# Running sums of two graph passes: one store per eight units into a staging area

**Trace summary.** The page is one execution under the profiler, slowest core; times in us unless marked ns, Lnnn a source line. Parts: engine busy times, 40 slices in busy tenths (PEclk is TensorE's granted clock), DMA queues, the critical chain, the costliest instruction groups (busy, mean ns, idle before and its releaser), DMA issues. The chain is left out here.

```text
span 8781.1 us, 108951 instructions
## 1 busy us (share of the span) xinstructions
PE 5658.1 (64%) x20075; PEld 3536.2 (40%) x20075; DVE 5280.7 (60%) x11331; ACT 3278.3 (37%) x10998; POOL 4461.8 (51%) x4375
## 2 busy tenths in 40 slices
PE   4647788888885445577777747745656554555565
PEld 4524344444443312344444425633434442344443
DVE  7659488888886536688888846623444442333332
ACT  1224566666663234587877734400000000000000
POOL 4030355555652320676777732246665655666664
PEclk9978899999996567798989978966777776677776
DMA  7132677777775522667766751223333352333334
GB/s 237 29 76 94 209 240 234 241 236 235 245 235 170 187 66 93 200 238 235 242 235 238 227 140 61 67 79 101 111 115 110 113 108 82 100 108 112 112 112 86
DMA packets 485564, 1352.16 MB, mean 154 GB/s; under 512 B 131335, under 2 KB 225547, under 8 KB 484586
## 3 DMA queue, kind: packets, MB, share of 16 engines
q0 software_dynamic: 237920, 837.96, 32.9%
q1 hardware_dynamic: 204668, 441.41, 14.9%
q10 hardware_dynamic: 42668, 69.51, 2.5%
HBM read 1133.35 MB, written 546.45 MB: 191 GB/s over the span
## 5 line engine op out<-in xcount | busy, mean ns | idle before, releaser
L1188 POOL DMA_INDIRECT rows_e<-bundle,unit_src x1856 | 1770.5, 954 | 1180.6 <-issue 492.8
L1209 PE MATMUL acc_e<-rows_e,hot_e 128*128 128x256 f32 x3712 | 1288.1, 499 | 1081.1 <-DVE sums_e L1218 495.5
L965 POOL DMA_INDIRECT rows_e<-table,unit_src x928 | 1142.8, 1231 | 796.6 <-POOLq L238 354.5
L795 PE MATMUL acc_e<-rows_e,hot_e 128*128 128x512 f32 (+1 forms) x3712 | 1356.4, 516 | 182.3 <-issue 119.4
L606 POOL DMA_INDIRECT rows_e<-table,unit_src x928 | 1004.2, 1082 | 904.3 <-PE acc_e L795 496.1
L1209 PEld LDWEIGHTS acc_e<-rows_e,hot_e 128*128 128x128 f32 x3712 | 858.1, 249 | 1479.6 <-issue 1098.0
L784 ACT ACTIVATE rows_e<-rows_e 128x64 f32<-128x64 f32 x4640 | 1126.0, 340 | 1.9
L1218 DVE SCALAR_TENSOR_TENSOR sums_e<-sums_e,unit_keep,acc_e 128x256 f32<-128x256 f32 x928 | 444.4, 479 | 1125.4 <-remote 561.1
L795 PEld LDWEIGHTS acc_e<-rows_e,hot_e 128*128 128x128 f32 x3712 | 703.0, 197 | 761.6 <-issue 650.8
L1051 ACT ACTIVATE rows_e<-rows_e 128x64 f32<-128x64 f32 x3712 | 929.5, 337 | 38.2 <-issue 30.7
L2344 ACT ACTIVATE turned_f<-turn_f 128x512 f32<-128x512 f32 x98 | 58.6, 598 | 2298.1 <-DMA given_f<-bundle 1378.5
(11 more groups left out here) (437 smaller groups left out, 8672.6 us busy)
## 6 DMA issues: line engine op xcount, KB each, us to landing
bc<-bc_rows SPq DMA_DIRECT2D x226, 896.0 KB
summed<-sums_e SPq DMA_DIRECT2D x464, 390.0 KB
bundle<-sums_e SPq DMA_DIRECT2D x928, 128.0 KB
summed<-sums_e SPq DMA_DIRECT2D x464, 130.5 KB
given_f<-bundle ACTq DMA_DIRECT2D x98, 384.0 KB
rows_e<-table,unit_src POOLq DMA_INDIRECT x1856
rows_e<-bundle,unit_src POOLq DMA_INDIRECT x1856
summed<-zeros POOLq DMA_DIRECT2D x50, 390.0 KB, 17.9
```

Source lines behind the costliest of these rows:

```text
L795: mm = pe.matmul(self.acc[:, v % 2, a0:a1], self.hot[:, v % self.SUMS, e, :], self.rows[:, v, e, a0:a1], start=(e == 0), stop=(e == 1))
L965: pool.indirect_dma_start(self.rows[:, v, e, :], None, self.tab, bass.IndirectOffsetOnAxis(unit_src[:, u, e:e + 1], 0)).then_inc(self.land ...
L1188: pool.indirect_dma_start(self.rows[:, v, e, :], None, self.tab, bass.IndirectOffsetOnAxis(unit_src[:, u, e:e + 1], 0)).then_inc(self.land ...
L1209: mm = pe.matmul(self.acc[:, v % 2, 0:D], self.hot[:, v % self.SUMS, e, :], self.rows[:, v, e, :], start=(e == 0), stop=(e == 1))
```

**Old kernel.**

| | us |
|---|---|
| median of 3 runs | 8795.73 |
| lowest, highest | 8774.65, 8798.34 |
| the profiled execution's own time | 8783.11 |
| its span in the profile | 8781.1 |
| first and last running sum of the two passes | 5794.4, 8749.7 |

**Computes.**

```python
# L2
ego_emb = embeddings @ W1.T + b1
messages = edge_val[:, None] * embeddings[edge_src]
neighbor_emb = jax.ops.segment_sum(messages, edge_dst, num_segments=embeddings.shape[0])
interaction_emb = neighbor_emb * embeddings
side_emb = (neighbor_emb + interaction_emb) @ W2.T + b2
out = ego_emb + side_emb
out = jnp.where(out >= 0, out, LEAKY_SLOPE * out)
norm = jnp.sqrt(jnp.sum(out * out, axis=1, keepdims=True))
return out / jnp.maximum(norm, EPS)
# L3
self_term = x @ W
msg = x @ M
agg = jax.ops.segment_sum(msg[edge_src], edge_dst, num_segments=x.shape[0])
return jax.nn.relu(self_term + agg)
```

**Modification.** The running sums get 16 buffers (two halves of eight). After every eighth unit one transfer of 1 MB stores a half into a staging area in memory, `[128, 465, 256]`, one entry per unit. Nothing is stored by block any more: a block's load takes `h` and `x` from a bundle that is now two parts wide, and the sum, in a transfer of its own, from the staging entry of the block's last unit (`ends`, computed once in the planning stage; for a block without units the last, zeroed entry). The one-hots keep eight buffers. Clearing the sums of the bundles beforehand (98 zero-fills by GpSimd) is gone, and the count of steps reserved for a block in e2 is 70 in place of 50.

```diff
-                for v in range(self.SUMS):
-                    sp.sem_inc(self.stored[v], 16)
+                for h in range(2):
+                    sp.sem_inc(self.staged[h], 16)
...
                 dve.wait_ge(self.s_pe, u + RING + 1)
-                dve.wait_ge(self.stored[at_], 16 * (2 * i + v // self.SUMS + 1))
+                if v % UB == 0:
+                    dve.wait_ge(self.staged[v // UB], 16 * (i + 1))
                 dve.wait_ge(self.s_sum, u + 2)
...
             def store_sums(self, i, v):
-                u = i * RING + v
-                block = sp.value_load(unit_block[0:1, ds(u, 1)], min_val=0, max_val=SKIP)
+
+                if v % UB < UB - 1:
+                    return
+                u, half = i * RING + v, v // UB
                 sp.wait_ge(self.s_sum, u + 3)
-                sp.dma_start(self.bundle[:, 0:D][ds(block * P, P), :], self.sums[:, v % self.SUMS, :],
-                             cond=(block < SKIP)).then_inc(self.stored[v % self.SUMS], 16)
+                sp.dma_start(stage[:, ds(u - UB + 1, UB), :], self.sums[:, half * UB:(half + 1) * UB, :]).then_inc(self.staged[half], 16)
...
                 if steps:
-                    for b in range(self.SUMS):
-                        act.wait_ge(self.stored[b], 16 * (2 * i + half))
+                    for h in range(2):
+                        act.wait_ge(self.staged[h], 16 * (i + max(half, 1 - h)))
                         act.sem_inc(act_passed, 1)
...
-                for b in bundles:
-                    for t in range(T):
-                        yield pool.dma_start(b[t * P:(t + 1) * P, 0:D], zeros[:, 0:D]).then_inc(emptied, 16)
...
+            yield chain.apart((dve, lambda: dve.tensor_scalar(none[:, :], cols[:, 0:1], 0.0, None, ALU.is_equal)),
+                              (dve, lambda: dve.tensor_scalar(ends_f[:, :], begins[:, 1:2], -1.0, float(UNITS + 1), ALU.mult, ALU.add)))
+            yield chain.step(dve, lambda: dve.tensor_tensor(none[:, :], none[:, :], ends_f[:, :], ALU.mult))
+            yield chain.step(dve, lambda: dve.scalar_tensor_tensor(ends_f[:, :], begins[:, 1:2], -1.0, none[:, :], ALU.add, ALU.add))
...
+            def load_block(ch, j, bundle):
+
+                block, end = block_of(j), block_of(j, ends, UNITS)
+                return ch.move(lambda e: e.dma_start(given[:, 1:3, :].rearrange("p k d -> p (k d)"), bundle[ds(block * P, P), :]),
+                               lambda e: e.dma_start(s3, stage[:, ds(end, 1), :].rearrange("p o d -> p (o d)")))
```

More of the change, by code:

```diff
@@ L210, in graph_stack_kernel @@
         h_dram = scratch("h_dram", [ROWS, D])
-        bundles = [scratch(f"bundle{k}", [(SKIP + 1) * P, 3 * D]) for k in range(2)]
+        bundles = [scratch(f"bundle{k}", [ROWS, 2 * D]) for k in range(2)]
+        stage = scratch("stage", [P, UNITS + 1, D])
         x_dram = scratch("x_dram", [NP, D])
@@ L257, in graph_stack_kernel @@
         order_low = sb("order_low", [1, T], I32)
+        ends = sb("ends", [1, T], I32)
         start_i = sb("start_i", [P, NC], I32)
@@ L297, in graph_stack_kernel @@
             for b in bundles:
-                copies.append(lambda b=b: sp.dma_start(b[NP:ROWS, :], zeros[:, 0:3 * D]))
+                copies.append(lambda b=b: sp.dma_start(b[NP:ROWS, :], zeros[:, 0:2 * D]))
+            copies.append(lambda: sp.dma_start(stage[:, UNITS, :], zeros[:, 0:D]))
             for c in range(2):
@@ L1158, in graph_stack_kernel @@
             ROUNDS = UNITS // RING
-            SUMS = 8
+            SUMS, HOTS = RING, 8
             COLLECT, STORE = 2, 3
@@ L1165, in __init__ @@
                 self.weighted, self.bundle = weighted, bundle
-                self.tab = at(bundle, 0, [[D, 3 * ROWS], [1, D]])
+                self.tab = at(bundle, 0, [[D, 2 * ROWS], [1, D]])
                 self.rows = lsb(f"rows_{name}", [P, RING, 2, D])
-                self.hot = lsb(f"hot_{name}", [P, self.SUMS, 2, P])
+                self.hot = lsb(f"hot_{name}", [P, self.HOTS, 2, P])
                 self.sums = lsb(f"sums_{name}", [P, self.SUMS, D])
@@ L1171, in __init__ @@
                 self.landed = [sem(f"landed_{name}{v}") for v in range(RING // 2)]
-                self.stored = [sem(f"stored_{name}{v}") for v in range(self.SUMS)]
+                self.staged = [sem(f"staged_{name}{h}") for h in range(2)]
                 self.s_hot, self.s_pe, self.s_sum = (sem(f"{n}_{name}") for n in ("hot", "pe", "sum"))
@@ L1193, in one_hot @@
                 u = i * RING + v
-                dve.wait_ge(self.s_pe, u + RING - self.SUMS + 1)
+                dve.wait_ge(self.s_pe, u + RING - self.HOTS + 1)
                 for e in range(2):
@@ L1197, in one_hot @@
                     if self.weighted:
-                        last = dve.tensor_scalar(self.hot[:, v % self.SUMS, e, :], iota[:, :], rel, w, ALU.is_equal, ALU.mult)
+                        last = dve.tensor_scalar(self.hot[:, v % self.HOTS, e, :], iota[:, :], rel, w, ALU.is_equal, ALU.mult)
                     else:
-                        last = dve.tensor_scalar(self.hot[:, v % self.SUMS, e, :], iota[:, :], rel, None, ALU.is_equal)
+                        last = dve.tensor_scalar(self.hot[:, v % self.HOTS, e, :], iota[:, :], rel, None, ALU.is_equal)
                 last.then_inc(self.s_hot, 1)
@@ L1208, in sum_rows @@
                 for e in range(2):
-                    mm = pe.matmul(self.acc[:, v % 2, 0:D], self.hot[:, v % self.SUMS, e, :], self.rows[:, v, e, :],
+                    mm = pe.matmul(self.acc[:, v % 2, 0:D], self.hot[:, v % self.HOTS, e, :], self.rows[:, v, e, :],
                                    start=(e == 0), stop=(e == 1))
@@ L1291, in run @@
                     self.store_sums(n - 1, v)
-                for v in range(self.SUMS):
-                    act.wait_ge(self.stored[v], 16 * (UNITS // self.SUMS + 1))
+                for h in range(2):
+                    act.wait_ge(self.staged[h], 16 * (self.ROUNDS + 1))
                 for j in range(2 * n - self.AFTER, T + 1):
@@ L1367, in count_beside @@
                     targets.products(n, n % 2)
-                    for _ in range(2):
-                        next(clearing, None)
+                    next(clearing, None)
                     yield
@@ L1423, in plan_units @@
             begins = lsb("begins", [P, 2])
+            ends_f, none = lsb("ends_f", [P, 1]), lsb("none", [P, 1])
             place = lsb("place", [P, 1])
@@ L1504, in plan_units @@
             yield chain.step(pe, lambda: pe.matmul(small[0:1, 256:256 + T], lane[0:T, 0:1], pair[0:T, 0, :], start=True, stop=True))
+            yield chain.step(pe, lambda: pe.matmul(small[0:1, 320:320 + T], ends_f[0:T, 0:1], pair[0:T, 0, :], start=True, stop=True))
             yield chain.step(pe, lambda: pe.matmul(row_ps[:, :], named[0:T, :], past[0:T, :], start=True, stop=True))
@@ L1508, in plan_units @@
             yield chain.step(dve, lambda: dve.tensor_copy(order[:, :], small[0:1, 256:256 + T]))
+            yield chain.step(dve, lambda: dve.tensor_copy(ends[:, :], small[0:1, 320:320 + T]))
             yield chain.step(dve, lambda: dve.tensor_scalar(order_low[:, :], small[0:1, 256:256 + T], float(T - 2), None, ALU.min))
@@ L1732, in graph_stack_kernel @@
                 pass
-            pool.wait_ge(emptied, 16 * (3 * T + 1))
+            pool.wait_ge(emptied, 16 * (T + 1))
             for k in range(2):
@@ L2303, in merge @@
                 yield ch.step(dve, lambda: dve.tensor_tensor(a3, a3, l3, ALU.add))
-                yield ch.move(lambda e: e.dma_start(blk(bundles[0][:, 2 * D:3 * D]), a3))
+                yield ch.move(lambda e: e.dma_start(blk(bundles[0][:, D:2 * D]), a3))
                 yield from layer_norm(ch, a3, l3, st, relu=True)
-                yield ch.move(lambda e: e.dma_start(blk(bundles[0][:, D:2 * D]), l3))
+                yield ch.move(lambda e: e.dma_start(blk(bundles[0][:, 0:D]), l3))
             in_lanes(lanes, merge, 8)
@@ L2332, in graph_stack_kernel @@
             chain.step(dve, lambda: dve.tensor_tensor(b1[:, :], b1[:, :], b2[:, :], ALU.add))
-            chain.step(dve, lambda: dve.tensor_scalar(unit_src[:, :, :], unit_src[:, :, :], 3, 1, ALU.mult, ALU.add))
+            chain.step(dve, lambda: dve.tensor_scalar(unit_src[:, :, :], unit_src[:, :, :], 1, None, ALU.logical_shift_left))
             for e in (sp, pool, pe, dve, act):
@@ L2348, in interact @@
             def interact(ch, j):
-                block = block_of(j)
-                yield ch.move(lambda e: e.dma_start(given[:, :, :].rearrange("p k d -> p (k d)"), bundles[0][ds(block * P, P), :]))
+                yield load_block(ch, j, bundles[0])
                 yield ch.step(dve, lambda: dve.scalar_tensor_tensor(s3, h3, 1.0, s3, ALU.add, ALU.mult))
@@ L2374, in renew @@
                 block = block_of(j)
-                yield ch.move(lambda e: e.dma_start(bundles[1][:, D:3 * D][ds(block * P, P), :],
```

(6 more changed lines are left out.)

**After the run.** New time over old: 1.0077, so slower.

The changed kernel took 8854.56 us (median of 9 runs, 8839.56 to 8868.56); the kernel before, in runs of the same sessions, 8787.77 us. The ratio is 1.0077, with a 95% interval of 1.0065 to 1.0088: about 67 us slower.

The account below looks back on a forecast made before the run. The sync queue's stores were taken to bound the two passes, with GpSimd's gathers next; of up to 690 us, about 390 us was taken, small terms being about 10 us each way, giving 8405 us, range 8260 to 8640.

Parts of the forecast that it names:

- The sync queue is nearly full, 2.97 us per store: Two passes: the sync engine's 928 conditional stores take 2.97 us each, close to a unit's whole period of about 3.18 us.
- The remote waits of VectorE are stores landing: Before the running sum: 561.1 us of VectorE idle time ending "remote" was read as stores landing and freeing buffers.
- The bytes stay the same: Stores of the passes: unchanged bytes, transfers of one partition eight times longer, a 1 MB store landing within its half's eight units.
- Next comes GpSimd, up to 690 us to win: Both passes: gathers at 2.44 us per unit, 2263 us, bound next; up to 690 us back, about 390 us taken.
- Small terms cancel: 98 fewer early zero-fills give perhaps 10 us; short planning steps and a second load per block cost about 10 us.
- The strongest way to the other side: Passes: 1 MB stores delay gathers and block loads, landing too late; 3 us per eight units, about 9140 us; slower 0.06.

**Why the prediction was wrong.**

**The main cause.** The stores that the change bundles were not on the path. With all 928 of them taken out of the kernel before, it ran at 0.9996 of its time (0.998 to 1.0012). The two passes wait on their gathers, on GpSimd's own 2.51 us per unit and on products that come late while gathers run: with one gather per unit in place of two, the changed kernel fell from 8854.56 to 7822.87 us, while with one product per unit in place of two and both gathers it stayed at 8812.47 us (one run each). The change leaves the gathers alone, so it had nothing to give. Its cost is for a good part in its additions: the planning steps and the second load per block together made the kernel before slower by a factor of 1.0056 (1.0032 to 1.0079), where the whole change measured 1.0077 (1.0065 to 1.0088). Of the loss, about 25 us lie ahead of the passes, by the average start of the passes in the traces with and without the change's planning and fills; most of the rest lies in the second pass, and its cause is open.

**"The sync queue is nearly full, 2.97 us per store": this step failed.** It took the span of the passes (2955 us), subtracted the queue's named waits for sums (203.2 us), and called the rest work. But a profile's list of waits is not complete, and its complement is not busy time: with the stores taken out of the kernel before, the list named 1582.0 of 2942.0 us, though the queue then had no store to issue. The trace of the kernel before had a row that says so, the sync queue's issue of the store (shortest, median and longest in ns):

```profile
L1225 SPq DMA_DIRECT2D bundle<-sums_e x928: 2/73/1443, 5795.3 to 8751.9; - x186
```

It has 73 ns for the median issue. All recorded instructions of the queue for these stores (reading the block number, testing it, the issue) add up to some 1,490 us, 1.6 us per store, or half of the 3.18 us of a unit: work, but no full queue.

**"The remote waits of VectorE are stores landing": this step failed.** The kernel before had 561.1 us of them. Without a single store in the passes it had 680.8 us. The recorded semaphore events tell what ended them: in the kernel before (all 126), in the changed one (all 139) and in the kernels with the stores out, one gather or one product, each "remote" wait before a running sum ended with an update of the semaphore that counts products. They are called remote because no product's modelled end lies within 1.5 us of the update. The trace of the changed kernel shows such waits, at the start of the second pass, where the ring of gathered tiles still has free places. Instructions in order of time, with the idle time before each and what ended it (GpSimd's seven equal gathers between 7374.29 and 7381.80 us left out):

```profile
7372.30 0.48 DVE L1222 SCALAR_TENSOR_TENSOR sums_e<-sums_e,unit_keep,acc_e 128x256 f32<-128x256 f32 x1 [7.92 <-remote]
7372.69 0.47 DVE L1203 TENSOR_SCALAR hot_e<-iota,unit_rel 128x128 f32<-128x128 f32 x2
7372.89 1.35 PEld L1212 LDWEIGHTS acc_e<-rows_e,hot_e 128*128 128x128 f32 x4 [3.54 <-issue]
7372.92 2.04 PE L1212 MATMUL acc_e<-rows_e,hot_e 128*128 128x256 f32 x4 [2.85 <-issue]
7373.04 0.95 POOL L1191 DMA_INDIRECT rows_e<-bundle,unit_src  x1 [0.30 <-issue]
...
7382.80 0.48 DVE L1222 SCALAR_TENSOR_TENSOR sums_e<-sums_e,unit_keep,acc_e 128x256 f32<-128x256 f32 x1 [9.63 <-remote]
7383.06 0.95 POOL L1191 DMA_INDIRECT rows_e<-bundle,unit_src  x1 [0.30 <-issue]
7383.19 0.48 DVE L1203 TENSOR_SCALAR hot_e<-iota,unit_rel 128x128 f32<-128x128 f32 x2
7383.40 1.35 PEld L1212 LDWEIGHTS acc_e<-rows_e,hot_e 128*128 128x128 f32 x4 [9.15 <-issue]
```

A unit's four matmuls are issued at once, with 2.04 us modelled for them, and only the unit before it can still be under way on TensorE. Yet the semaphore by which VectorE learns of products moves only every 10 us or so, and each sum follows at once. Meanwhile GpSimd issues a gather every 1.25 us. The kernel before, at the start of its second pass, goes at the same step:

```profile
7333.48 0.48 DVE L1218 SCALAR_TENSOR_TENSOR sums_e<-sums_e,unit_keep,acc_e 128x256 f32<-128x256 f32 x1 [9.62 <-remote]
...
7344.71 0.48 DVE L1218 SCALAR_TENSOR_TENSOR sums_e<-sums_e,unit_keep,acc_e 128x256 f32<-128x256 f32 x1 [10.36 <-remote]
```

With one product per unit the step is half as long:

```profile
7441.82 0.48 DVE L1222 SCALAR_TENSOR_TENSOR sums_e<-sums_e,unit_keep,acc_e 128x256 f32<-128x256 f32 x1 [4.72 <-remote]
...
7447.49 0.48 DVE L1222 SCALAR_TENSOR_TENSOR sums_e<-sums_e,unit_keep,acc_e 128x256 f32<-128x256 f32 x1 [4.80 <-remote]
```

So the "remote" waits are waits for products that are reported late. Two other readings don't fit. The products do not wait for their rows: those of the product that starts at 7383.40 us had landed by 7371.78 us, by the recorded landings, and the next unit pair's by 7376.76 us, 29 us ahead of its first product. And the lower of the two levels of TensorE's granted clock (0.5) is not enough: it held from 7367.35 to 7425.37 us, but also from 7340.04 to 7360.52 us, where two products of a pair were reported 1.7 us apart (sums at 7354.16 and 7355.87 us).

**"The bytes stay the same": failed.** Queue q1 moved 108.66 MB more, since the condition had skipped 830 of 928 stores. It mattered little here: with the changed kernel's stores left out it stood at 1.0064 (1.004 to 1.0089) of the kernel before, against 1.0077 with them.

**"Next comes GpSimd, up to 690 us to win": the floor was nearly right, the gain was not.** A gather costs 0.95 us and 0.30 us until the next, 2.51 us per unit where the prediction had 2.44, which makes the floor 2329 us and not 2263. But the kernel was already held by its gathers, at 3.2 us per unit, and GpSimd's waits for free places in the ring (351.4 us for products and 258.4 us "remote" before, 349.6 and 301.2 us after) are the late products coming back to it. They were counted as a gap that the change would close.

**"Small terms cancel": failed.** Six short planning steps and the second load were put at 10 us; the two kernels that add them to the kernel before measured 17 us (2 to 31) for the load and 49 us (28 to 69) for both. The difference of the medians is 18 and 38 us. Ahead of the first layer's gathers the fewer zero-fills gave back some 4 to 9 us (these gathers begin at 960.2 us in the changed kernel and at 955.0 us without its stores, against 964.1 us with planning and all fills); two kernels that are the same up to there differ by 5 us, so this is rough.

**The strongest way to the other side** (1 MB stores land too late, 9140 us) was not what happened either: the time went up by a fifth of that, and leaving the stores out gave back only about 11 us (nothing to some 30 by the intervals).

**What stays open.** In the profiled executions the second pass takes 1470.3 us in the changed kernel and 1495.4 us in the one without its stores, but 1440.7 us before, 1437.5 us without the stores of the kernel before, 1431.7 us with the split load and 1419.5 us with the planning steps as well. Neither the split load nor the planning nor the stores account for it; the narrower rows of the bundle, the far-apart rows of the staging area and where the block's work falls between late products were not tried apart. Nor is it settled why products are reported late while gathers run. One gather less takes away both GpSimd's descriptor work and half of the gathered data, and these two were not separated. "SBUF — State Buffer" of the Trainium skill, section "SBUF: two separate sides", says that a DMA cannot be slowed by a compute operation and vice versa. If that holds here, the data written by the gathers would not be what delays the products; no run here decides it.

**What to carry to other kernels.**

A queue's load is read from what its instructions take and from taking them out, not from the span less its named waits. A "remote" wait names no cause: an experiment that removes the suspected source is cheap (here one kernel, ratio 0.9996) and belongs ahead of a rewrite that relies on it. Where a stage is fed by gathers, halving the gathers in one kernel and the products in another shows which of them the time hangs on (here 1032 us against 42); look at the granted clock of both before reading the numbers. Small additions to an early serial stage have to be measured: six short planning steps cost some 20 to 32 us here.

**What was not expected of the hardware.**

In the changed kernel's second pass GpSimd issued indirect gathers without a pause from 7345.47 to 7406.84 us, one every 1.25 us. For the first 19 us the sums kept up, two per pair of units as its rows landed:

```profile
7354.16 0.48 DVE L1222 SCALAR_TENSOR_TENSOR sums_e<-sums_e,unit_keep,acc_e 128x256 f32<-128x256 f32 x1 [7.56 <-PE acc_e L1212]
...
7355.87 0.48 DVE L1222 SCALAR_TENSOR_TENSOR sums_e<-sums_e,unit_keep,acc_e 128x256 f32<-128x256 f32 x1 [0.61 <-issue]
...
7359.14 0.48 DVE L1222 SCALAR_TENSOR_TENSOR sums_e<-sums_e,unit_keep,acc_e 128x256 f32<-128x256 f32 x1 [2.40 <-PE acc_e L1212]
...
7360.77 0.48 DVE L1222 SCALAR_TENSOR_TENSOR sums_e<-sums_e,unit_keep,acc_e 128x256 f32<-128x256 f32 x1 [0.75 <-issue]
```

After that a unit's two fp32 products of 128x128 by 128x256, modelled at 2.04 us, were reported only every 8 to 11 us (sums at 7372.30, 7382.80, 7394.00, 7405.20 and 7413.60 us). In the kernel with one product per unit, one product was reported every 5.7 us (7441.82, 7447.49). It ended after GpSimd had paused twice for a free place in its ring (next gathers at 7413.83 and 7421.59 us): units then followed each other in about 1 us (sums at 7426.73, 7427.91 and 7428.70 us), at the higher level of the granted clock, although gathers ran every 1.25 us again. So the delay does not come with every gather: here it set in some 19 us into an unbroken run of them. With one gather per unit in place of two, the "remote" waits before the sums shrank from 661.4 to 96.1 us. What in the chip causes it is not known from these runs.
